# Gate and up of a SwiGLU in groups of four chunks instead of pairs

### Which function is being tuned?

```python
v = jnp.einsum('bsd,ed->bse', x, Wkv[d:, :]) + bkv[d:]
def step(W, inp):
    xt, vt = inp
    y = xt @ W.T
    err = y - vt
    gW = scale * (err.T @ xt)
    return (W - eta * gW, y)
...
gate = jnp.einsum('bsd,hd->bsh', x, wg)
up = jnp.einsum('bsd,hd->bsh', x, wu)
h = jax.nn.silu(gate) * up
return jnp.einsum('bsh,dh->bsd', h, wd)
```

### What was edited?

The first 24 chunks go through the front of the FFN (transposes, `x3hi`, `x3lo`, gate, up, silu, h) in six groups of four, the last eight in four pairs as before. In a group of four, gate fills one PSUM bank and up the other, 512 columns each, so that the next tile waits for `h` of the one before it. `down` stays in pairs of chunks. The load of the bias column `b_col` moves from ScalarE's queue, where it stood behind `eta` and two weight matrices, to the second place on the sync queue. The order of the steps is new on all engines.

```diff
-    GROUPS = CHUNKS // GC
+    PAIRS = CHUNKS // GC
+    SIZES = [4] * 6 + [2] * 4
+    GROUPS = len(SIZES)
+    START = [sum(SIZES[:c]) for c in range(GROUPS + 1)]
...
+        def tile_rows(c, t):
+            n = SIZES[c]
+            if n > GC:
+                return ps_ffn[0][:], ps_ffn[1][:]
             if c == LAST:
-                return (ps_pq, ps_chain, ps_ffn[0])[t]
...
+                bank = (ps_pq, ps_chain, ps_ffn[0])[t]
+            elif c == LAST - 1:
+                bank = (ps_ffn[0], ps_ffn[1], ps_tgn)[t]
+            else:
+                bank = ps_ffn[t % 2]
+            return bank[:, 0:n, :], bank[:, n:2 * n, :]
...
             load_x(0)
+            sp.dma_start(b_col[:], bkv[0, D:2 * D].rearrange("(p o) -> p o", o=1)).then_inc(attn_params_loaded, 16)
...
-                s.activation(silu[ffn_buffer(c)][t][:], tile_bank(c, t)[:, 0:GC, :], ACT.Silu,
+                s.activation(silu[ffn_buffer(c)][t][:, 0:SIZES[c], :], tile_rows(c, t)[0], ACT.Silu,
                              scale=QSCALE * SQRT_D).then_inc(silu_done, 1)
...
-            act.dma_start(b_col[:], bkv[0, D:2 * D].rearrange("(p o) -> p o", o=1)).then_inc(attn_params_loaded, 16)
...
-                v.scalar_tensor_tensor(out=h[ffn_buffer(c)][t][:], in0=tile_bank(c, t)[:, GC:2 * GC, :],
-                                       scalar=QSCALE * QSCALE * SQRT_D, in1=silu[ffn_buffer(c)][t][:],
+                v.scalar_tensor_tensor(out=h[ffn_buffer(c)][t][:, 0:SIZES[c], :], in0=tile_rows(c, t)[1],
+                                       scalar=QSCALE * QSCALE * SQRT_D,
+                                       in1=silu[ffn_buffer(c)][t][:, 0:SIZES[c], :],
                                        op0=ALU.mult, op1=ALU.mult).then_inc(h_done, 1)
...
             def gate_up(c, t):
-                bank = tile_bank(c, t)
+                gate, up = tile_rows(c, t)
...
+                elif SIZES[c] > GC:
+                    pe.wait_ge(h_done, nth_tile(c, t - 1))
                 elif t == 2:
-                    pe.wait_ge(h_done, c * HT + 1)
-                for at_chunk, weights in ((0, gateT), (GC, upT)):
-                    flat = bank[:, at_chunk:at_chunk + GC, :].rearrange("p c r -> p (c r)")
-                    mm(flat, weights[:, t, :], x3hi[ffn_buffer(c)][:].rearrange("p c r -> p (c r)"),
+                    pe.wait_ge(h_done, nth_tile(c, 0))
+                for rows, weights in ((gate, gateT), (up, upT)):
+                    flat = rows.rearrange("p c r -> p (c r)")
+                    mm(flat, weights[:, t, :], rows_of(x3hi, c).rearrange("p c r -> p (c r)"),
                        start=True, stop=False)
...
             def xn3_transposed(c, j=None):
-                pe.wait_ge(xn3_done, c * GC + chunks(j).stop)
+                pe.wait_ge(xn3_done, START[c] + chunks(j, SIZES[c]).stop)
                 if c == 0:
                     pe.wait_ge(kt_done, max(EARLY) + 1)
-                elif j is None:
+                elif j is not None:
+                    pe.wait_ge(y_done, START[c] + j + 1)
+                elif SIZES[c - 1] > GC:
+                    pe.wait_ge(h_done, c * HT)
+                else:
                     pe.wait_ge(h_done, c * HT - 1)
```

More of the change, by code:

```diff
@@ L134, in ttt_swiglu_kernel @@
         KT = TT
-        y = [sb(f"y{c}", [P, GC, D]) for c in range(GROUPS)]
+        y = [sb(f"y{c}", [P, SIZES[c], D]) for c in range(GROUPS)]
         xn3 = y
@@ L141, in ttt_swiglu_kernel @@
         E = sb("E", [P, D])
[L143 to L146, removed]
+        ROOM = (2 * GC, 2 * GC, GC)
+        x3hi = [sb(f"x3hi{i}", [P, ROOM[i], P], F32R) for i in range(3)]
+        x3lo = [sb(f"x3lo{i}", [P, ROOM[i], P], F32R) for i in range(3)]
+        silu = [[sb(f"silu{i}_{t}", [P, ROOM[i], P]) for t in range(HT)] for i in range(3)]
+        h = [[sb(f"h{i}_{t}", [P, ROOM[i], P]) for t in range(HT)] for i in range(3)]
         squares = {i: [sb(f"squares{i}_{k}", [P, GC, D + 1]) for k in range(3)] for i in (2, 3, 4)}
@@ L269, in xn_written, with chunks @@
                 eng.wait_ge(xn_done, UNITS[u].stop - ON_VECTOR)
[L271 to L272 removed]
+        def chunks(j, n=GC):
+            return slice(0, n) if j is None else slice(j, j + 1)
         def nth(c, j):
@@ L337, in inverse_root @@
             def inverse_root(c, i, j=None):
-                js = chunks(j)
-                cols = slice(c * GC + js.start, c * GC + js.stop)
-                pool.wait_ge(sq_done[i], c * GC + js.stop)
+                js = chunks(j) if i == 4 else chunks(j, SIZES[c])
+                first = c * GC if i == 4 else START[c]
+                cols = slice(first + js.start, first + js.stop)
+                pool.wait_ge(sq_done[i], first + js.stop)
                 g.tensor_tensor(rstd[i][:, cols], meansq[i][:, cols], neg_half[:, js],
@@ new lines, in _ @@
+            i_plus_nt(8)
+            rstd_of_x(15)
+            rstd_of_x(16)
+            shift_xn(12)
+            inverse_root(2, 2)
+            shift_xn(13)
+            inverse_root(0, 4)
+            shift_xn(14)
+            i_plus_nt(9)
+            inverse_root(2, 3)
+            i_plus_nt(10)
+            inverse_root(1, 4)
+            shift_xn(15)
+            inverse_root(3, 2)
+            i_plus_nt(11)
+            inverse_root(2, 4)
+            shift_xn(16)
+            inverse_root(3, 3)
@@ L503, in square_x2 @@
             def square_x2(c, j=None):
-                for i in range(GC)[chunks(j)]:
-                    n = c * GC + i
+                for n in range(START[c], START[c + 1])[chunks(j, SIZES[c])]:
                     act.wait_ge(x2_done, n + 1)
-                    if i == chunks(j).start:
-                        act.wait_ge(padded_x, place(n)[0] + 1)
-                    square_sum(3, c, i, X[:, n, :], neg_mean[:, n:n + 1], 1.0)
+                    act.wait_ge(padded_x, place(n)[0] + 1)
+                    square_sum(3, n, X[:, n, :], neg_mean[:, n:n + 1], 1.0)
             def evict_xt(u):
@@ L674, in _ @@
             take_y(5, 0)
-            square_ffn(1)
+            take_y(5, 1)
+            evict_nsq(9)
+            evict_x3hi(1)
+            evict_e(6, 0)
+            evict_q(8)
+            evict_xt(10)
+            square_ffn(0)
+            square_x2(2)
+            silu_tile(1, 0)
+            evict_e(6, 1)
+            take_y(6, 0)
+            evict_kt(8)
+            evict_nsq(10)
+            write_xn(15)
+            silu_tile(1, 1)
+            evict_e(7, 0)
+            square_ffn(1)
@@ new lines, in _ @@
+            take_y(6, 1)
+            evict_xt(11)
+            silu_tile(1, 2)
+            evict_q(9)
+            evict_e(7, 1)
+            write_xn(16)
+            take_y(7, 0)
+            evict_x3hi(2)
+            evict_kt(9)
+            take_y(7, 1)
+            evict_nsq(11)
+            evict_e(8, 0)
+            square_ffn(2)
+            evict_q(10)
+            evict_xt(12)
+            silu_tile(2, 0)
+            evict_e(8, 1)
+            take_y(8, 0)
+            evict_kt(10)
@@ L676, in _ @@
+            square_x2(3)
+            silu_tile(2, 1)
+            evict_e(9, 0)
+            square_ffn(3)
+            evict_q(11)
+            take_y(8, 1)
+            evict_nsq(12)
+            silu_tile(2, 2)
+            evict_xt(13)
+            take_y(9, 0)
+            evict_e(9, 1)
+            evict_kt(11)
+            evict_x3hi(3)
+            take_y(9, 1)
+            evict_e(10, 0)
+            evict_q(12)
             square_x2(4)
             silu_tile(3, 0)
+            square_ffn(4)
@@ new lines, in _ @@
+            evict_kt(13)
+            evict_e(11, 1)
+            take_y(11, 0)
+            silu_tile(4, 0)
+            evict_xt(15)
+            square_ffn(6)
+            take_y(11, 1)
+            evict_e(12, 0)
+            silu_tile(4, 1)
+            evict_q(14)
+            square_x2(5)
+            evict_e(12, 1)
+            square_ffn(7)
+            silu_tile(4, 2)
+            evict_nsq(15)
+            evict_kt(14)
+            take_y(12, 0)
+            evict_xt(16)
+            take_y(12, 1)
@@ L947, in write_x2 @@
                 dve.wait_ge(rstd_done[2], nth(c, j))
-                dve.wait_ge(y_done, c * GC + chunks(j).stop)
-                for i in range(GC)[chunks(j)]:
-                    n = c * GC + i
+                dve.wait_ge(y_done, START[c] + chunks(j, SIZES[c]).stop)
+                for i in range(SIZES[c])[chunks(j, SIZES[c])]:
+                    n = START[c] + i
                     v.scalar_tensor_tensor(out=X[:, n, 0:D], in0=y[c][:, i, :], scalar=rstd[2][:, n:n + 1],
@@ L955, in write_xn3 @@
                 dve.wait_ge(rstd_done[3], nth(c, j))
-                dve.wait_ge(x2_done, c * GC + chunks(j).stop)
-                for i in range(GC)[chunks(j)]:
-                    n = c * GC + i
+                dve.wait_ge(x2_done, START[c] + chunks(j, SIZES[c]).stop)
+                for i in range(SIZES[c])[chunks(j, SIZES[c])]:
+                    n = START[c] + i
```

(191 more changed lines are left out.)

1025 lines of the change are left out of this document (334 added, 691 removed).

### What does the profiler show before the change?

The page is one execution under the profiler, slowest core; times in us unless marked ns, Lnnn a source line. Parts: engine busy times, 40 slices in busy tenths (PEclk is TensorE's granted clock), DMA queues, the critical chain, the costliest instruction groups (busy, mean ns, idle before and its releaser), DMA issues.

```text
span 125.7 us, 3639 instructions
## 1 busy us (share of the span) xinstructions
PE 118.2 (94%) x1058; PEld 116.2 (92%) x1058; DVE 95.8 (76%) x391; ACT 99.3 (79%) x434; POOL 72.8 (58%) x131
## 2 busy tenths in 40 slices
PE   6949999999999999999999999999999999999960
PEld 6739999999999999999999999999999999988950
DVE  1687999999889978867787767777587685977840
ACT  0577899999999898797998885968687797897740
POOL 5369676846999945885559056432344443464260
PEclk9995999999999999999999999999999999999999
DMA  1465333200000100001010011010110101011112
GB/s 34 126 185 167 108 103 101 85 0 8 0 3 0 41 6 22 22 5 42 6 36 8 11 31 40 9 29 13 39 29 21 34 8 47 6 41 28 31 44 64
DMA packets 10241, 5.12 MB, mean 41 GB/s; under 512 B 880, under 2 KB 10224, under 8 KB 10224
## 3 DMA queue, kind: packets, MB, share of 16 engines
q1 hardware_dynamic: 9240, 4.59, 13.1%
q10 hardware_dynamic: 984, 0.33, 1.1%
HBM read 2.82 MB, written 2.10 MB: 39 GB/s over the span
## 4 chain that ended last, share of the span: by engine, by line
PE 86%; DMA 3%; ACTq 2%; DVE 2%; ACT 2%; issue 1%; POOL 1%; POOLq 0%
PE ps_down L1358 15%; PE ps_ffn L1341 9%; PE ps_ffn L1343 8%; PE ps_tgn L1375 6%; PE ps_y L1303 6%; PE ps_chain L1311 5%; PE ps_y L1315 5%; PE ps_pq L1413 5%; PE ps_tgn L1382 5%; PE ps_pq L1391 4%; PE ps_pq L1398 3%; DMA b_col<-L_attn_bkv_dram 3%; PE ps_pq L1405 3%; PE ps_tgn L1369 3%; PE ps_ffn L1426 2%; ACTq L573 1%
## 5 line engine op out<-in xcount | busy, mean ns | idle before, releaser
L341 POOL TENSOR_TENSOR rstd<-meansq,neg_half 128x2 f32<-128x2 f32 (+1 forms) x52 | 35.5, 686 | 39.4 <-ACT squares L474 38.8
L1358 PE MATMUL ps_down<-downT,h 128*128 128x128 f32 x174 | 24.1, 277 | 0.0
L1358 PEld LDWEIGHTS ps_down<-downT,h 128*128 128x128 f32 x174 | 21.6, 192 | 0.6 <-DVE h L881 0.4
L881 DVE SCALAR_TENSOR_TENSOR h<-ps_ffn,silu 128x256 f32<-128x256 f32 x45 | 18.1, 415 | 2.8 <-ACT silu L479 2.5
L479 ACT ACTIVATE silu<-ps_ffn 128x256 f32<-128x256 f32 x45 | 17.2, 385 | 3.1 <-PE ps_ffn L1343 2.2
L1341 PE MATMUL ps_ffn<-x3hi,gateT 128*128 128x256 f32 x45 | 15.8, 351 | 0.2 <-DVE h L881 0.2
L347 POOL TENSOR_TENSOR rstd<-var,neg_half 128x2 f32<-128x2 f32 (+1 forms) x17 | 12.4, 728 | 4.8 <-DVE var L901 4.8
L876 DVE SCALAR_TENSOR_TENSOR UT<-ps_chain,neg_c,UT 128x128 f32<-128x128 f32 x31 | 10.8, 348 | 5.2 <-PE ps_chain L1311 4.8
L357 POOL TENSOR_SCALAR xs<-xn 128x256 f32<-128x256 f32 (+1 forms) x17 | 14.3, 849 | 0.2 <-DVE xn L914 0.2
L500 ACT ACTIVATE xn<-X,shift,rstd 128x128 f32<-128x128 f32 x30 | 13.1, 489 | 0.5 <-POOL shift L352 0.5
L474 ACT ACTIVATE squares<-X,neg_mean 128x129 f32<-128x129 f32 x32 | 12.7, 407 | 0.9 <-DVE X L951 0.8
(11 more groups left out here) (156 smaller groups left out, 352.9 us busy)
## 6 DMA issues: line engine op xcount, KB each, us to landing
X<-L_attn_x_dram SPq DMA_DIRECT2D x31, 64.0 KB
out_dram<-X SPq DMA_DIRECT2D x30, 64.0 KB
gate_i<-L_ffn_w_gate_dram SPq DMA_DIRECT2D x1, 192.0 KB, 3.1
up_i<-L_ffn_w_up_dram SPq DMA_DIRECT2D x1, 192.0 KB, 3.6
down_i<-L_ffn_w_down_dram SPq DMA_DIRECT2D x1, 192.0 KB, 3.6
out_dram<-X ACTq DMA_DIRECT2D x2, 64.0 KB
X<-L_attn_x_dram ACTq DMA_DIRECT2D x1, 64.0 KB
w_rows<-L_attn_W_dram ACTq DMA_DIRECT2D x1, 64.0 KB, 2.6
```

The lines of the kernel that those rows point to most:

```text
L341: g.tensor_tensor(rstd[i][:, cols], meansq[i][:, cols], neg_half[:, js], ALU.pow).then_inc(rstd_done[i], 1)
L881: v.scalar_tensor_tensor(out=h[ffn_buffer(c)][t][:], in0=tile_bank(c, t)[:, GC:2 * GC, :], scalar=QSCALE * QSCALE * SQRT_D, in1=silu[ffn_b ...
L1358: last = mm(down_rows(c, j), h[ffn_buffer(c)][t][:, j, :], downT[:, t, :], start=(t == 0), stop=(t == HT - 1))
```

### How fast was the old version?

| | before |
|---|---|
| median of 3 runs | 127.78 us (127.05 to 128.31) |
| the profiled execution | 127.69 us |
| its span | 125.7 us |
| TensorE matmuls busy | 118.2 us (94%), 1058 instructions |
| VectorE busy | 95.8 us (76%) |
| ScalarE busy | 99.3 us (79%) |
| GpSimd busy | 72.8 us (58%) |
| TensorE's share of the chain that ended last | 86% |
| mean granted clock of TensorE | 0.985 |

### What was predicted before the run?

TensorE was taken to bound the kernel, its matmuls busy for 118.2 of 125.7 us. The sum was 127.8 - 1.4 - 0.4 - 0.5 - 0.5 + 0.3 = 125.3 us, range 123.2 to 128.0 us.

### What happened to the run time?

Slower: a run takes 1.1% more time than it did.

The changed kernel took 129.16 us (median of 4 runs, 129.04 to 129.75) beside 128.01 us for the kernel before (127.05 to 128.31). The ratio is 1.0109, with a 95% interval from 1.0061 to 1.0158: slower by about 1.1%.

What follows compares the result with a forecast made beforehand.

Steps and rivals of the forecast that it cites:

- Wide tiles save 1.8 us of TensorE's queue: FFN front, 24 chunks: 36 tiles become 18 with 512 columns, 1.4 us less, and 0.4 us for fixed matmul parts.
- The bias column gives 0.5 us: Kernel start: loaded from the sync queue, the column lands over a microsecond earlier than 7.34 us; 0.5 us counted.
- The new wait for silu and h leaves 0.3 us of holes: Between wide tiles: the next waits some 1.5 us, other matmuls cover about 1 to 2 us; 0.3 us lost.
- The rival: Waits for h, x3hi and x3lo uncovered, 0.2 us at some 24 hand-overs: 129.5 us; slower by over 1% got 0.12.
- 0.5 us is gained where more work fills the holes near the end: Near the kernel's end: more work fills TensorE's holes, 0.5 us gained.

Runs made afterwards that it cites:

- the later series: Runs of the kernel before, unchanged, timed beside the last two experiments (pairs in the new order, statistics later); median 127.99 us.

### Why was the prediction wrong?

The forecast was 125.3 us, faster by 2%; the kernel became slower by 1.1%, from 128.01 to 129.16 us. The main cause is the new order of the steps, in which the FFN starts some 5 us later, and not the width of the tiles. With all tiles back at 256 columns but in the new order the kernel took 129.68 us, and with the old order, the same tiles and the new start's warm matmuls 126.43 us. By these times the order costs about 3 us, the start gives back 1.4, and the wide tiles themselves give 0.4 to 0.5.

The traces say how much of this holds for the changed kernel. For the same work in TensorE's queue, from 24 us to the end, it takes 3.0 us longer than the kernel before. Of these, 1.0 us between 24 and 39 us and 0.7 us in the last fifth of the work are lost in the same stretches with 256 columns too: they belong to the order, whatever the width. The other 1.2 us come with steps that are four chunks long: 0.7 us between 24 and 39 us went when the residual and normalization steps ahead of the FFN were made narrow, and 0.5 us farther on when half of silu and h was left out.

The terms of the sum, one by one:

- *Wide tiles save 1.8 us of TensorE's queue: 1.4 because a cost of 0.08 us is paid once per tile, 0.4 because a part of each matmul is fixed.* The 1.4 us were mis-sized, and their reason was wrong. The forecast took the longer first matmul of a tile (0.20 us against 0.12) for a cost paid once per tile. The float32 step ahead of it is shortened by the same 0.08 us, so it is a shift in the records. Without it a narrow tile costs 0.48 us and a wide one 0.93, so that eighteen wide tiles for thirty-six narrow ones save 18 x 0.03, or 0.5 us (0.4 us by the mean distances between starts, 118.9 and 232.5 ns). That is the size of the 0.4 us alone; the 1.4 us were not there.
- *The bias column gives 0.5 us.* It did. Moved alone, the column put the kernel before ahead by 0.46 us in the trace.
- *Left out: the three extra warm matmuls.* They were in the diff and not in the sum. Alone they brought the kernel before from 127.52 to 126.43 us, 0.95 us in the trace: from 9 to 12 us TensorE then ran at 2.4 GHz, where it had run mostly at 1.2.
- *The new wait for silu and h leaves 0.3 us of holes, because the new order puts other matmuls between.* The waits were there and were somewhat larger: with half of silu and h left out the kernel took 128.62 us, 0.5 us less (0.6 us in the trace). The rival, that these waits cost 0.2 us at each of some 24 hand-overs and the time ends at 129.5 us, came near the measured 129.16 us by luck: its 4.8 us of waits were overrated, and the time went elsewhere. Its own figures give 129.8 us, the sum without the 0.3 us for holes and with 4.8 us.
- *0.5 us is gained where more work fills the holes near the end.* This is the step that failed. The forecast took the new order as a place to put waiting work and read it only around one wide tile. It did not ask when the FFN can start at all. A group of four needs four chunks' y first, and the first gate tile moved from 27.8 to 33.1 us, the first `down` from 32.6 to 42.3 us. TensorE then had only the chain and the systems ahead of it, whose steps depend on each other, and needed 16.2 us for 14.5 us of the old kernel's progress between 24 and 39 us. The FFN work that wasn't done there did not fill the end; it was left over, and the last fifth of the work took 0.7 us longer instead of 0.5 us less. 2.3 us more of matmuls stand behind the chain's end, which came at 111.7 instead of 112.2 us although the start had been 1.4 us faster.

How the 3 us divide is thus settled in part. That the later start of the FFN is what makes the order slow is argued: it fits all the traces, but it was not isolated: no run had the late start alone, and none had groups of four in another order throughout. So it stays open whether a better order for groups of four exists. Three steps moved a little later in VectorE's queue brought nothing (129.33 us).

The Trainium skill says, on its page "TensorE: Matmul & The Clock Gate", in the section on architectural detail, that ScalarE and VectorE are strict first-in first-out queues. The trace agrees: at 34.9 us an input of h was ready, and h began 0.5 us later, behind four residual updates.

### What carries over to other kernels?

A larger group delays the first result of the group, so ask of a wider tile when its consumer can start, what fills the engine until then, and what is left over when the filler has run out; here the order cost about 3 us, and the wider matmuls saved 0.5 us at most. Where a change comes with a new order, time the order by itself, with the old sizes in the new places, before the sizes are blamed. Read a matmul's cost from the distance between the starts around the whole tile, neighbours included, and look at the granted clock of the first stretch before a gain there is put down to a transfer.

### What did the runs show of the hardware?

Three more warm matmuls at the start were worth 0.95 us by the clock that followed. In the kernel before TensorE was busy for 1.38 of the 3 us from 6 to 9 us, and then, though busy throughout, ran with a mean granted clock of 0.56 from 9 to 12 us, most of it at 1.2 GHz. Four records of `gram` took 1.22 us there, and 0.71 us in the changed kernel:

```profile
11.45 1.22 PE L1375 MATMUL ps_tgn<-XT 128*128 128x128 f32 x4
```

```profile
10.67 0.71 PE L1322 MATMUL ps_tgn<-XT 128*128 128x128 f32 x4
```

With the three warm matmuls the kernel before was busy for 2.23 us from 6 to 9 us, its clock rose at 7.1 us (the starts of records come 0.21 us apart ahead of it and 0.11 us behind), and it was at 2.4 GHz from 9 to 12 us. How busy the stretch from 6 to 9 us was does not tell the outcome: the changed kernel was busy for 1.86 us of it and stayed at 2.4 GHz, the kernel before with the bias column moved alone for 1.89 us, and its clock fell. Which of the three matmuls matters was not tried.

The Trainium skill's page "TensorE: Matmul & The Clock Gate" says in its Part 1 that the throttled state is the default and that activity releases it. The trace agrees: in the changed kernel the records of the warm matmuls start 0.21 us apart at first and 0.11 us apart from 5.0 us on. The profile's clock column shows 1.00 all the same for that first stretch (sixteen records in 3 us), so it is not to be relied on ahead of the clock's first change:

```profile
1.50:4.50 3.00, 3.00 (x16) 3.00 (x16) 1.39 (x9) 0.80 (x1) 1.17 (x4) 1.00 0.27 55
```

The times of the kernel before go with the mean granted clock, but not in one direction: of nineteen runs, twelve at 0.981 to 0.986 took 127.04 to 127.60 us, three at 0.973 took 128.42 to 128.77, and four at 1.00 took 127.89 to 128.25. In the later series one run at 0.992 took 126.25 us, as short as with the warm matmuls. Only one execution of the kernel before has a trace (0.985, 127.69 us), so what the start of the others did stays open.

A matmul of 512 float32r columns cost 0.233 us from start to start and one of 256 columns 0.12 us: one wide matmul in place of two narrow ones saves about 3%.
